# Epsilon inside the statistics, first keys in halves, ScalarE sums for the last softmaxes, four shared experts in the last tile, and a new order

**Profile.** One profiled execution on the slowest core, in us unless ns is written; L12 is line 12 of the kernel. 1 busy time (PEld: TensorE's weight loads), 2 busy tenths in 40 slices (PEclk: granted clock), 3 DMA queues, 4 the chain that ended last, 5 costly groups with the idle time before them and its releaser, 6 DMA issues.

```text
span 121.8 us, 3213 instructions; the slowest of 8 cores (116.9 to 121.8 us)
## 1 busy us (share of the span) xinstructions
PE 106.5 (87%) x1092; PEld 84.4 (69%) x1092; DVE 97.9 (80%) x266; ACT 77.1 (63%) x297; POOL 67.8 (56%) x122
## 2 busy tenths in 40 slices
PE   7999608899799999997999999999989999999700
PEld 2566408789598787796788899878877868677600
DVE  5757349688869988797597999889997899988882
ACT  2134925589889989999999879999583010113000
POOL 5442068669739359799396899769550411104120
PEclk9999996899999999999999999999999999999985
DMA  3899832279301860002002001100000001000102
GB/s 91 215 242 235 155 118 99 52 259 416 140 8 43 226 253 0 5 3 86 5 0 86 5 0 61 34 0 0 5 3 0 0 0 43 0 0 8 43 0 86
DMA packets 5474, 9.21 MB, mean 76 GB/s; under 512 B 969, under 2 KB 2641, under 8 KB 5202
## 3 DMA queue, kind: packets, MB, share of 16 engines
q1 hardware_dynamic: 5026, 8.80, 24.0%
q10 hardware_dynamic: 432, 0.21, 0.7%
HBM read 6.65 MB, written 0.52 MB: 59 GB/s over the span
## 4 chain that ended last, share of the span: by engine, by line
PE 46%; DVE 27%; DMA 9%; issue 5%; ACT 4%; SPq 4%; POOL 2%; DVEq 0%
PE bank L341 14%; DMA x_in<-in_x 9%; DVE scratch L1131 9%; PE bank L474 8%; PE bank L348 6%; PE bank L493 5%; PE bank L361 5%; PE bank L465 5%; ACT probs L764 3%; DVE neg_max_A L1042 2%; PE bank L449 1%; DVE stats L941 1%; DVE normed L961 1%; DVE normed L986 1%; SPq L245 1%
## 5 line engine op out<-in xcount | busy, mean ns | idle before, releaser
L764 ACT ACTIVATE probs<-bank,neg_max_A 128x128 f32<-128x128 f32 x64 | 20.7, 421 | 1.0 <-DVE neg_max_A L1042 1.0
L764 ACT ACTIVATE probs<-bank,neg_max_B 128x128 f32<-128x128 f32 x64 | 20.9, 428 | 0.3 <-DVE neg_max_B L1042 0.2
L474 PE MATMUL bank<-ident,probs 128*128 128x128 f32 x128 | 19.5, 284 | 0.7 <-DVE probs_t L1061 0.5
L474 PEld LDWEIGHTS bank<-ident,probs 128*128 128x128 f32 x128 | 15.5, 146 | 2.9 <-issue 1.7
L1131 DVE SCALAR_TENSOR_TENSOR scratch<-bank,gates,scratch 128x256 f32<-128x256 f32 x30 | 14.4, 481 | 1.8 <-PE bank L348 0.2
L774 ACT ACTIVATE probs_t<-bank 128x512 f32<-128x512 f32 x24 | 14.6, 650 | 1.8 <-PE bank L474 1.7
L348 PE MATMUL bank<-w_experts_hi,u_hi 128*128 128x512 f32 (+1 forms) x34 | 14.4, 424 | 0.8 <-DVE scratch L1131 0.7
L348 PE MATMUL bank<-w_experts_lo,u_hi 128*128 128x512 f32 (+1 forms) x34 | 13.0, 382 | 0.0
L348 PE MATMUL bank<-w_experts_hi,u_lo 128*128 128x512 f32 (+1 forms) x34 | 13.0, 381 | 0.0
L1453 POOL TENSOR_TENSOR inv_sums<-probs 128x256 f32<-128x256 f32 x16 | 11.7, 729 | 2.3 <-ACT probs L764 1.9
L1350 POOL TENSOR_TENSOR rstd<-var_eps,neg_half 128x1 f32<-128x1 f32 x8 | 4.7, 593 | 14.1 <-DVE var_eps L945 14.1
(11 more groups left out here) (137 smaller groups left out, 269.0 us busy)
## 6 DMA issues: line engine op xcount, KB each, us to landing
w_experts_f<-in_experts SPq DMA_DIRECT2D x2, 1024.0 KB, 7.4
k_masked<-scratch SPq DMA_DIRECT2D x14, 128.0 KB, 2.1
rows<-in_line SPq DMA_DIRECT2D x3, 256.0 KB, 7.3
x_in<-in_x SPq DMA_DIRECT2D x4, 128.0 KB, 6.2
out<-x_in SPq DMA_DIRECT2D x4, 128.0 KB, 1.7
ctx_t<-in_ctxT SPq DMA_DIRECT2D x3, 128.0 KB, 11.0
w_Ak<-in_Ak SPq DMA_DIRECT2D x1, 256.0 KB, 3.3
w_Aq<-in_Aq SPq DMA_DIRECT2D x1, 256.0 KB, 5.7
```

The costliest lines, as they stand in the source:

```text
L474: done = pe.transpose(bank[:, i * P:(i + 1) * P], probs[prob_slot(tag, t)][:, b * GROUP + i, :], ident[:])
L764: done = act.activation(probs[prob_slot(tag, t)][:, n, :], score_banks[b][:, i * P:(i + 1) * P], ACT.Exp, bias=neg_max[tag][t][:, n:n + 1] ...
```

**Timings so far.**

- median of 3 runs: 121.42 us (120.49 to 122.24)
- profiled execution, span of its slowest core: 121.8 us
- spans of its cores: 116.9 to 121.8 us
- TensorE busy: 106.5 us, 87%
- VectorE busy: 97.9 us, 80%
- ScalarE busy: 77.1 us, 63%
- GpSimd busy: 67.8 us, 56%
- moved by DMA: 9.21 MB

**Task.**

```python
def cross(query, key, value, mask):                     # A: 16 heads of 16
    q, k, v = (split_heads(a @ W.T + b) for ...)
    s = where(mask, -1e9, q @ k.T / sqrt(16))
    return merge(softmax(s) @ v) @ Wo.T + bo

def ffn(x):                                             # B
    q = k = project(rope(x)); v = project(x)            # causal, 16 heads
    x1 = layer_norm(x + attention(q, k, v) @ Wo.T + bo, ln1_w, ln1_b)
    gates = softmax(x1 @ gate_w.T + gate_b)             # 8 experts, best 2 kept
    moe = sum over the chosen e of gate_e * (x1 @ expert_w[e].T + expert_b[e])
    return layer_norm(x1 + moe, ln2_w, ln2_b)

x = x + tanh(g_xattn) * cross(layernorm(x), ctx, ctx, mask)
x = x + tanh(g_ffn) * ffn(layernorm(x))
# x, ctx: (32, 128, 256) f32, every layernorm with eps 1e-5
```

**Patch.** Every layernorm's epsilon enters as a third triple (count 0, mean 0, sum 256 * eps) behind the two that bn_stats writes, so that bn_aggr gives the variance with epsilon; the separate add is gone. The keys of tile 0 are made in two halves, the low part of the second on VectorE. ScalarE sums all banks of the softmaxes B2 and B3. In the last tile ScalarE scales four experts and GpSimd adds them; a join on VectorE takes them in just before expert 7. The first operation of the applied normalisations 1 and 2 no longer waits for the root. Transfers, banks and all programs have a new order.

```diff
-POOL_SUMS = 2
+SHARED = {0: (), 1: (), 2: (), 3: (1, 0)}
+JOINED = (3,)
+POOL_SUMS = {("A", 0): 2, ("A", 1): 2, ("A", 2): 2, ("B", 0): 2, ("A", 3): 2, ("B", 1): 2, ("B", 2): 0, ("B", 3): 0}
...
# statistics, and the inverse root on GpSimd
-                dve.bn_stats(stats[n][t][:], src).then_inc(sem["st_" + n], 1)
+                dve.bn_stats(stats[n][t][:, 0:6], src).then_inc(sem["st_" + n], 1)
...
-                dve.bn_aggr(mean_var[n][t][:], stats[n][t][:]).then_inc(sem["mv_" + n], 1)
-                dve.wait_ge(sem["mv_" + n], t + 1)
-                dve.tensor_scalar(var_eps[n][t][:], mean_var[n][t][:, 1:2], EPS, None, ALU.add).then_inc(sem["ve_" + n], 1)
+                dve.bn_aggr(mean_var[n][t][:], stats[n][t]).then_inc(sem["mv_" + n], 1)
...
+                dve.memset(all_stats[:, :, 6:8], 0.0).then_inc(sem["c_eps"], 1)
+                dve.memset(all_stats[:, :, 8:9], EMBED * EPS).then_inc(sem["c_eps"], 1)
...
-                pool.tensor_tensor(rstd[n][t][:], var_eps[n][t][:], neg_half[:], ALU.pow).then_inc(sem["rs_" + n], 1)
+                pool.tensor_tensor(rstd[n][t][:], mean_var[n][t][:, 1:2], neg_half[:], ALU.pow).then_inc(sem["rs_" + n], 1)
...
# first keys, low part (GpSimd takes c = 0, VectorE c = 1)
-                pool.tensor_tensor(k_lo[0].rearrange("p odd c k -> p c odd k"), first_heads,
-                                   k_hi[0].bitcast(F32).rearrange("p odd c k -> p c odd k"), ALU.subtract).then_inc(sem["first_kl"], 1)
+                pool.tensor_tensor(k_lo[0][:, :, c, :], first_heads[:, c], k_hi[0][:, :, c, :].bitcast(F32),
+                                   ALU.subtract).then_inc(sem[f"first_kl{c}"], 1)
...
# exponentials
-                                          accum_out=sums[tag][t][:, n:n + 1] if b >= POOL_SUMS else None)
+                                          accum_out=sums[tag][t][:, n:n + 1] if b >= POOL_SUMS[tag, t] else None)
...
# last tile
+            def join_sum(t):
+
+                place = CHAINS[t].index("join")
+                dve.wait_ge(sem["moe"], sums_before(t) + place)
+                dve.wait_ge(sem["shared"], shares_before(t + 1))
+                dve.tensor_tensor(moe[t][(place + 1) % 2], shared[t][:], moe[t][place % 2], ALU.add).then_inc(sem["moe"], 1)
...
# order of the transfers on SyncE
+            load_line()
             load_x(0)
             load_weight("Ak")
             load_weight("Aq")
+            load_x(1)
+            load_ctx(1)
+            load_rope()
+            load_masks()
             load_weight("Av")
-            load_ctx(1)
-            load_gate()
+            load_x(2)
             load_x(3)
-            load_line()
-            load_x(1)
-            load_masks()
             load_ctx(2)
-            load_x(2)
+            load_expert_bias()
+            load_experts(0)
+            load_ctx(3)
+            spread_keys("A", 1)
             load_weight("Bq")
...
             load_weight("Ao")
...
# start of TensorE's program
-            warm_up(11)
+            warm_up(10)
+            row_spread(0)
+            A_x_t(0)
             A_k(0)
-            warm_up(3)
-            A_x_t(0)
-            warm_up(2)
             A_q(0)
             seed("A", 0)
             A_k(1)
             scores("A", 0, 0)
             scores("A", 0, 1)
-            row_spread(0)
+            A_x_t(1)
+            A_q(1)
             A_v(0)
...
# end of VectorE's program
+            stats_v(2)
             apply_v(1)
-            stats_v(2)
             bias_sum(3)
-            expert_sum(0, 3)
-            expert_sum(1, 3)
+            apply_v(2)
             expert_sum(4, 3)
             expert_sum(5, 3)
             expert_sum(6, 3)
+            join_sum(3)
             expert_sum(7, 3)
             stats_v(3)
-            apply_v(2)
             apply_v(3)
```

More of the change, by code:

```diff
@@ L32 @@
 PROB_SLOTS = 2
-POOL_SUMS = 2
 W_STAGES = 2
-COPIED_BY = ("act", "act", "act", "dve")
-COPIES = {engine: COPIED_BY.count(engine) for engine in ("act", "dve")}
+TILES = 4
+SHARED = {0: (), 1: (), 2: (), 3: (1, 0)}
+JOINED = (3,)
 PHASES = (("A", 0), ("A", 1), ("A", 2), ("B", 0), ("A", 3), ("B", 1), ("B", 2), ("B", 3))
-WORK_USES = (
[L45 to L66, removed]
[3 rows of a table removed]
@@ new lines, with copies, pool_banks @@
+COPIED_BY = {phase: ("act", "act", "act", "dve") for phase in PHASES}
+POOL_SUMS = {("A", 0): 2, ("A", 1): 2, ("A", 2): 2, ("B", 0): 2, ("A", 3): 2, ("B", 1): 2, ("B", 2): 0, ("B", 3): 0}
+def copies(tag, t, b):
+    engine = COPIED_BY[tag, t][b]
+    before = sum(COPIED_BY[tag, tile].count(engine) for tile in range(t))
+    return engine, before + COPIED_BY[tag, t][:b + 1].count(engine)
+def pool_banks(tag, t):
+    return sum(POOL_SUMS[tag, tile] for tile in range(t))
+WORK_USES = (
+    ("rows", 0, 1), ("A_x_t", 0, 3), ("A_k", 0, 0), ("A_q", 0, 3), ("A_k", 1, 1),
+    ("A_x_t", 1, 3), ("A_q", 1, 0), ("A_v", 0, 2), ("A_k", 2, 3), ("A_pt0", 0, 1),
+    ("A_pt1", 0, 0), ("A_pt2", 0, 2), ("A_x_t", 2, 1), ("A_pt3", 0, 3), ("A_q", 2, 0),
+    ("A_r", 0, 2), ("A_att", 0, 1), ("A_v", 1, 3), ("A_o", 0, 1), ("A_k", 3, 0),
+    ("A_pt0", 1, 2), ("A_pt1", 1, 1), ("A_pt2", 1, 3), ("A_r", 1, 0), ("A_pt3", 1, 1),
+    ("A_att", 1, 2), ("B_rope_t", 0, 3), ("B_k", 0, 1), ("A_v", 2, 0), ("B_q", 0, 2),
+    ("A_pt0", 2, 1), ("A_o", 1, 3), ("A_pt1", 2, 0), ("A_pt2", 2, 2), ("A_x_t", 3, 1),
+    ("B_y_t", 0, 3), ("A_att", 2, 0), ("A_pt3", 2, 1), ("A_q", 3, 3), ("A_r", 2, 2),
+    ("B_v", 0, 1), ("A_o", 2, 0), ("B_pt0", 0, 3), ("B_pt1", 0, 2), ("B_pt2", 0, 0),
+    ("B_rope_t", 1, 1), ("B_y_t", 1, 1), ("B_r", 0, 3), ("B_k", 1, 2), ("B_pt3", 0, 0),
+    ("A_v", 3, 1), ("B_att", 0, 3), ("B_q", 1, 0), ("B_o", 0, 2), ("A_pt0", 3, 3),
+    ("A_pt1", 3, 1), ("A_pt2", 3, 0), ("B_rope_t", 2, 2), ("A_r", 3, 1), ("A_pt3", 3, 3),
+    ("u_t", 0, 0), ("A_att", 3, 2), ("B_k", 2, 1), ("A_o", 3, 3), ("B_v", 1, 2),
+    ("gate", 0, 0), ("B_q", 2, 1), ("B_pt0", 1, 2), ("B_y_t", 2, 0), ("B_pt1", 1, 3),
+    ("B_pt2", 1, 0), ("B_r", 1, 3), ("gates_t", 0, 0), ("B_pt3", 1, 2), ("B_rope_t", 3, 3),
+    ("B_att", 1, 1), ("bias", 0, 0), ("B_pt0", 2, 3), ("B_k", 3, 2), ("B_o", 1, 1),
+    ("B_v", 2, 3), ("B_pt1", 2, 2), ("B_q", 3, 0), ("B_pt2", 2, 1), ("B_pt3", 2, 3),
+    ("B_r", 2, 2), ("B_y_t", 3, 3), ("u_t", 1, 0), ("B_att", 2, 1), ("pair0", 0, 2),
+    ("gate", 1, 0), ("B_pt0", 3, 3), ("B_o", 2, 1), ("pair1", 0, 0), ("B_v", 3, 2),
+    ("B_pt1", 3, 3), ("pair2", 0, 1), ("u_t", 2, 3), ("B_pt2", 3, 2), ("pair3", 0, 0),
+    ("gates_t", 1, 2), ("B_pt3", 3, 1), ("gate", 2, 3), ("B_att", 3, 2), ("B_r", 3, 1),
+    ("bias", 1, 3), ("pair0", 1, 0), ("B_o", 3, 1), ("pair1", 1, 2), ("pair2", 1, 0),
+    ("gates_t", 2, 1), ("pair3", 1, 3), ("bias", 2, 2), ("u_t", 3, 0), ("pair0", 2, 1),
+    ("pair1", 2, 3), ("gate", 3, 0), ("pair2", 2, 1), ("pair3", 2, 2), ("pair1", 3, 0),
+    ("gates_t", 3, 1), ("pair0", 3, 3), ("bias", 3, 1), ("pair2", 3, 0), ("half6", 3, 2),
@@ L81, with sums_before, scaled_before, shares_before @@
     "B_r": ("B_rt", 1, 1), "B_att": ("B_ot", 1, 1), "B_o": ("B_res", 1, 1),
-    "u_t": ("u_lo", 1, 1), "gate": ("logits", 2, 2), "gates_t": ("gates_t", 1, 1), "bias": ("moe", 9, 1),
+    "u_t": ("u_lo", 1, 1), "gate": ("logits", 2, 2), "gates_t": ("gates_t", 1, 1),
 }
[L84 to L93, removed]
+CHAINS = []
+for _t in range(TILES):
+    _rest = [e for e in range(EXPERTS) if e // 2 not in SHARED[_t]]
+    CHAINS.append(["bias"] + (_rest[:-1] + ["join"] + _rest[-1:] if _t in JOINED else _rest))
+PAIR_ORDER = [SHARED[t] + tuple(p for p in range(EXPERT_PAIRS) if p not in SHARED[t]) for t in range(TILES)]
+def sums_before(t):
+    return sum(len(CHAINS[tile]) for tile in range(t))
+def scaled_before(t):
+    return sum(2 * len(SHARED[tile]) for tile in range(t))
+def shares_before(t):
+    return sum(2 * len(SHARED[tile]) - (tile in JOINED) for tile in range(t))
+FREED_ONCE = {("A_k", 0): ("first_kf", CHUNKS)}
+for _t in range(TILES):
+    FREED_ONCE["bias", _t] = ("moe", sums_before(_t) + 1)
+    for _n, _pair in enumerate(SHARED[_t]):
+        FREED_ONCE[f"pair{_pair}", _t] = ("scaled", scaled_before(_t) + 2 * _n + 2)
+    for _pair in PAIR_ORDER[_t][len(SHARED[_t]):]:
+        FREED_ONCE[f"pair{_pair}", _t] = ("moe", sums_before(_t) + CHAINS[_t].index(2 * _pair + 1) + 1)
+for _e in (6, 7):
+    FREED_ONCE[f"half{_e}", TILES - 1] = ("moe", sums_before(TILES - 1) + CHAINS[TILES - 1].index(_e) + 1)
 def freed_by(use, t):
@@ L99, in freed_by @@
         return FREED_ONCE[use, t]
+    if use[1:4] == "_pt":
+        engine, count = copies(use[0], t, int(use[4]))
+        return f"{use[0]}_pt_{engine}", count
     name, each, place = FREED_BY[use]
@@ L178, in build @@
         mask_add = per_tile("mask_add", [P, GROUPS, P], BF16)
-        stats = {n: per_tile(f"stats_{n}", [P, 6]) for n in "AB12"}
+        all_stats = sb("all_stats", [P, 4 * tiles, 9])
+        stats = {n: [all_stats[:, "AB12".index(n) * tiles + t, :] for t in range(tiles)] for n in "AB12"}
```

(114 more changed lines are left out.)

529 lines of the change are left out of this document (253 added, 276 removed), and 3 rows, old and new, of the table WORK_USES.

**Estimate beforehand.** Three stretches were taken to set the end: the start's wait for data, an all but full TensorE from 60 to 104 us, and VectorE's closing work. 121.4 - 0.9 - 0.3 - 1.6 = 118.6 us, range 116.0 to 121.2.

**Outcome.** New time over old: 1.024, so slower.

The kernel became slower. Its median is 125.01 us (5 runs, 123.55 to 126.06) against 121.42 us before (120.49 to 122.24); the ratio is 1.024, with a 95% interval of 1.014 to 1.034. The profiled execution took 123.77 us, with a slowest core of 122.0 us: in every run the time is the span of the slowest core and 1.8 us more. Ratios leave out executions in which one die ran slower at a lower clock or that were over 1.5% above the fastest of their kernel; medians are over all runs.

A forecast was written before the change was run, and what follows sets the result against it.

The forecast's parts named there:

- The full middle: 60 to 104 us: TensorE's work unchanged, ScalarE gains sixteen sum reads, VectorE loses reductions and epsilon adds; gain 0.3 us.
- The start: Loading: wait for the third tile's x stays, but tile 1's queries come before it, so scores start sooner; gain 0.9 us.
- The operations in the middle: 60 to 104 us: sum reads moved to ScalarE, reductions and epsilon adds off VectorE, none the full engine; within the 0.3 us.
- The end: Last tile and closing chain on VectorE: join replaces two sums, 0.7 us; shorter chain and freed VectorE, 0.9 us; together 1.6 us.
- The strongest way to the other side: Start: 1 MB of experts ahead of tile 1's keys and w_Ao, 3.5 to 5 us of transfers; ends at about 121.5 us.

**Why the prediction was wrong.**

A time of 118.6 us was forecast, with a range of 116.0 to 121.2 us, and 125.01 us was measured. The main cause of the loss is one placement in the new order. The gate decision of tile 0 was put ahead of the maxima, transposes and exponentials of the second-last softmax, where TensorE, VectorE and ScalarE all had to wait for it. With that decision and its bias product moved behind the scores of the last softmax the kernel took 121.92 us instead of 125.21 us, and its ratio to the kernel before went from 1.027 (1.014 to 1.039) to 0.993 (0.988 to 0.998). From the causal mask of the sixth softmax to the end of the span, the eight cores took 64.4 to 66.2 us in one profile of the changed kernel and 64.7 to 66.8 us in another, and 63.2 to 63.3 us with the decision moved. They had taken 63.0 to 63.1 us before.

- **The full middle, counted as a gain of 0.3 us: this step failed.** The prediction took TensorE's work between 60 and 104 us as unchanged and added up durations on the other engines. It never asked whether the new sequence of waits keeps TensorE fed. The programs of the two kernels showed the move: the transpose of the gates from behind the scores of the last softmax to ahead of the last probabilities of the softmax two before it. The page before showed that TensorE had no slack to hide it in, 19.94 us busy of 20. After the change it waited 1.8 us for the gates on every core, and then, on core 0, 1.2 us for the keys of the last softmax, which the same delay had made late. From 60 to 84 us it was busy 20.5 to 21.5 us on the eight cores instead of 23.9 to 24.0 us.
- **Most of the wait came from operations stretched beside GpSimd's.** The operation that writes the gates, 128x8 elements, took 1.13 us instead of 0.23 us and ended with a 1.26 us subtraction of GpSimd. With GpSimd held back until the gates were written it took 0.23 us and TensorE's wait fell to 0.9 us. Two earlier operations of the chain still took 0.54 and 0.52 us in that run, against 0.21 and 0.17 us with the decision behind the last scores, so an estimate of 0.7 us of the wait that was left is of the same kind. With the decision moved back by one step only it met GpSimd's next subtraction, took 1.13 us again, and TensorE again waited 1.72 us. The Trainium skill, in "SBUF — State Buffer", section "Who interferes with whom", says that a VectorE instruction that uses both of its ports, as tensor_scalar may, and a GpSimd instruction exclude each other for the whole of the one that came first; the trace agrees, since the gates end with the subtraction.
- **The clock, which the prediction didn't count.** TensorE fell to the lower of its two levels (0.57 granted from 68 to 72 us on core 6) behind the wait on two of the eight cores in one profile and on five of eight in another. That lengthened the step between the masks of the last two softmaxes from 12.1 to 13.6 us there. With the decision moved behind the last scores no core fell between 60 and 104 us. The Trainium skill, "TensorE: Matmul & The Clock Gate", section "What's actually happening", says that the throttled state is the default and that activity lifts it; the trace agrees, as the fall comes behind the wait and not ahead of it. As the time is that of the slowest of eight cores, the loss is more than the mean: in its 5 runs the cores' mean span was 119.7 to 120.8 us and the slowest core took 121.8 to 124.3 us, where the kernel before, in the runs beside the experiments, had a mean of about 118.5 us and a slowest core of about 120 us.
- **The start, counted as a gain of 0.9 us.** The trace before showed a core that waited until 16.78 us for its x, and this was taken for the normal case. It was an unusual execution: the slowest core spanned 121.8 us there, and 19 other runs of the same kernel had a median of 121.98 us, which is 120.2 us of span. On such a core the gain was real, 2.3 us, since its sixth softmax began at 56.43 instead of 58.73 us, but on core 0 there was none, 53.98 instead of 53.86 us. Over the eight cores the sixth mask came at 55.6 us on the mean in the one profile before and at 55.5 us with the new operations in the old order. In five profiles with the new load order and the shorter warm-up it came at 54.4 to 56.1 us, 55.0 us on the mean. By these single profiles the mean core gained about 0.5 us. TensorE also fell to its lower level more often between 8 and 27 us, on 18 cores of these five profiles' 40, against 2 of 16 in the old order. What that costs, and which part of the new start does it, was not tried.
- **The operations in the middle, part of the same 0.3 us: the sign was wrong.** The sums that went to ScalarE were counted as free, since ScalarE wasn't the full engine. With all new operations in the old order, TensorE waited 0.4 us for ScalarE's exponentials ahead of the last mask, and the step from the mask before took 11.2 instead of 10.7 us. That the added sums made them late is likely, but they were not tried alone.
- **The end, counted as a gain of 1.6 us: the mechanism held.** In that same run, from the last mask to the end of the span took 40.1 to 40.2 us instead of 42.1 to 42.3 us, a gain of 2.0 us. VectorE's closing work, from its last block of expert sums on, took 4.3 instead of 6.1 us on core 0, since a join stands in it for two of the sums, and the epsilon add and one of two normalisations have gone from it. Together with the middle that is 1.5 us, where 0.3 and 1.6 us had been counted. In the time of the slowest core it was 1.2 us, 120.79 against 121.98 us, ratio 0.993 (0.990 to 0.997).
- **The strongest way to the other side was named wrongly.** It was a load of 1 MB of experts ahead of keys and output weights, by which the start would lose what the end gains. In the profile after, no core waits for the output weights, no wait for keys before 56 us is over 1.2 us, and the sixth mask comes at 54.7 us on the mean instead of 55.6 us. Moving the gate decision, with the load order kept, brought the time back to that of the kernel before.

A second, smaller cause is the rest of the new order. With the gate decision moved, the cores took 63.2 to 63.3 us from the sixth mask to the end, where the old order with the same operations took 61.5 to 61.6 us, with TensorE busy 54.8 to 55.0 us in both. Between 60 and 112 us TensorE has seven waits of 0.2 to 0.6 us on core 0, 2.5 us together, instead of one of 0.4 us. The earlier start gives a part back: the mean core span was 117.5 to 118.1 us in the runs that the ratio rests on, against 116.8 to 117.5 us in the old order. Their ratios to the kernel before can't be told apart. Which of the other moves makes which of these waits stays open.

**What to carry to other kernels.**

When a diff reorders in-order engines, find the engine that is full in the stretch and follow, for each operation that moved forward on it, the chain that must be done by then, on all engines. A sum of the durations that are added and removed says nothing of this. A tiny chain that three engines wait for is best put where its result has long been ready, and kept away from long GpSimd operations. Before a wait of one core is counted, compare that execution's time with the median: the slowest core of one profile may show an accident of that execution.

**What the runs showed of the hardware that was not expected.**

- An operation on 128x8 elements on VectorE took 1.13 us instead of 0.23 us beside a GpSimd subtraction of 128x512 elements, on all eight cores of all three traces where the two met. The same operation of the third tile took 0.73 us instead of 0.23 us in each trace of the new order, on core 0 of the changed kernel beside a GpSimd addition of 128x256 elements.
- One wait of 1.8 us in a stretch where TensorE was else full was followed by the lower clock on some cores and not on others, and it cost 1.5 us where it came. The same program had it on two cores in one profile and on five in another. With the gate decision one step later, it came behind the wait for keys instead, on three cores that had waited 1.4 to 1.7 us; a fourth waited 1.6 us and kept the full clock.
